# Two stages of a graph network rewritten as single phases in turns of seven blocks, with the loop-message products moved into the relation loop

## The chip, the cores and the metric

One core of one Trainium2 chip runs the whole network in one launch. The metric is device time of an execution, in microseconds. Engines: PE (TensorE, matrix products), DVE (VectorE), ACT (ScalarE), POOL (GpSimd), SP (SyncE, which issues transfers); each runs its own instructions in order and waits on semaphores.

## The reference, cut to what matters

6250 nodes with 256 features and 100,000 edges sorted by destination. Two graph attention layers (self loops only on the first 1250 nodes), then a relational layer:

```
h   = relu(layernorm(gat(x,  W1, 4 heads) + b1) * ln_g + ln_b)
x1  = layernorm(x + gat(h, W2, 1 head) + b2)
loop_message = where(in_degree > 0, x1 @ loop_weight, x1 @ evolve_loop_weight)
agg = segment_sum((x1[src] + rel_emb[etype]) @ weight_neighbor * alpha, dst)
out = layernorm(x1 + relu(agg) + loop_message)
```

`gat` is a softmax over the edges into a node, self loop included; `alpha` is exp(score)/exp(score) of one number.

## The kernel before, in words

Nodes lie in 49 blocks of 128 partitions (`NB`), edges in 782 tiles of 128; a step is one tile with one block, 16 steps make a turn (`U`), and there are 52 turns (`TURNS`). Each layer is a loop over turns: POOL gathers source rows by an indirect transfer per step, DVE makes a one-hot matrix of destinations (`hot`), PE multiplies it with the rows, DVE adds the product to the block's row of the accumulator `acc`, which stays in SBUF. Engines are ordered by semaphores alone; a phase (`k.phase()`) ends in a barrier of all engines that frees them.

Behind the first attention loop, stage 1 has two phases. `softmax_end` (line 1257) joins the self loops and divides by the denominators, in passes over all 49 blocks on DVE (lines 1322 to 1324). `gat_epilogue_1` (line 1372) then loads W2, its attention vectors and three rows (b1, ln_g, ln_b), adds b1 (line 1423), takes all statistics (`norm_factors`, line 1335) and runs `node_turns` over blocks in loops of seven (`NODE_U`): DVE normalizes and applies ln_g and ln_b (lines 1429 to 1434), ACT the relu, PE transposes (`pe_project`, line 594) and multiplies with W2 (line 605), DVE copies the transposed block out of PSUM (line 1440), ACT evacuates (lines 1465, 1467), SP stores rows of h2.

Behind the second loop, stage 2 is `softmax_end` again, during which x is loaded and POOL adds b2 in one instruction (line 1286); `gat_epilogue_2` (line 1472) adds it (line 1522), takes statistics, and per block DVE normalizes (line 1529), PE transposes and multiplies with both loop weights (512 columns) and the two score vectors, ACT reads the two messages with the factors `some` (line 1567) and the scores (lines 1569, 1570), DVE adds the messages to x1 (lines 1542, 1544), SP stores x1 rows and x1 + message.

The relation loop (`relation_steps`, line 1587): POOL gathers x1 rows with their score (line 1634), ACT makes relation one-hots (lines 1652, 1655) and exponentials (line 1660), DVE scores, weights and one-hots (lines 1700 to 1728), PE one product of 458 columns a step (line 1798), DVE adds it (line 1737). SP loads one row `dlow` a turn (line 1622). The gather of a step waits for the product 16 steps before it. The last stage (`relation_epilogue`) reads x1 + message back.

Of the kernel before, what the change touches and what calls it, by code (L numbers as in the profile page):

```python
# [109 lines left out]
def program(nc, a, out):  # L110
    with ExitStack() as top:
        k = Kernel(nc, a, out, top)
        edge_structure(k)
        first_projection(k)
        with ExitStack() as ctx:
            acc = gat_layer(k, ctx, HEADS, k.h1_d)
            gat_epilogue_1(k, acc)
        with ExitStack() as ctx:
            acc = gat_layer(k, ctx, 1, k.h2_d)
            gat_epilogue_2(k, acc, Residual(k, ctx))  # L120
        with ExitStack() as ctx:
            acc = relation_layer(k, ctx)
            relation_epilogue(k, acc)


class Kernel:


    def __init__(self, nc, a, out, ctx):
# [8 lines left out]
        self.xl_d = nc.dram_tensor("x1_and_loop_rows", (NB * P, D), F32, kind="Internal").ap()  # L138
# [17 lines left out]
        self.node_s = sb(ctx, "node_s", [P, 2 * HEADS, NB])  # L156

# [610 lines left out]
class Residual:  # L768


    def __init__(self, k, ctx):
        self.k = k
        self.x = k.sb(ctx, "x_all", [P, NB, D])
        self.b2 = k.sb(ctx, "b2_row", [P, D])

    def load(self, sp, s_zero, s_in):

        k = self.k
        sp.dma_start(self.b2[:, :], k.a["L0_gnn_b2"].partition_broadcast(P)).then_inc(s_in, 16)
        sp.dma_start(self.x[:, 0:NFULL, :], k.a["x"][0:NFULL * P, :].rearrange("(b p) d -> p b d", p=P)).then_inc(s_in, 16)  # L780
        sp.wait_ge(s_zero, 1)
        sp.dma_start(self.x[0:NLAST, NFULL, :], k.a["x"][NFULL * P:N, :]).then_inc(s_in, 16)


# [472 lines left out]
def softmax_end(k, C, acc, h_d, residual=None):  # L1257

    k.phase()
    nc, sb, sem = k.nc, k.sb, k.sem
    with ExitStack() as ctx:
        hs = sb(ctx, "h_self", [P, SELFB, D])
        e, m, z, fe, fs = (sb(ctx, n, [P, C, SELFB]) for n in ("e_self", "e_most", "none", "f_edges", "f_self"))
        other = sb(ctx, "no_loop", [P, SELFB])
        loop = sb(ctx, "loop", [P, SELFB])
        coef = sb(ctx, "coef", [P, C, NB])
        s_b2, s_xzero, s_res = sem("bias_added"), sem("residual_zeroed"), sem("residual_in")
        s_dve, s_h, s_x, s_f = sem("dve"), sem("h_in"), sem("exponents"), sem("factors")  # L1270
        first = slice(0, SELFB)
        with nc.Block() as block:

            @block.sync
            def _(sp):
                sp.dma_start(hs[:, :, :], h_d[0:SELFB * P, 0:D].rearrange("(b p) d -> p b d", p=P)).then_inc(s_h, 16)
                if residual is not None:
                    residual.load(sp, s_xzero, s_res)

            @block.gpsimd  # L1280
            def _(pool):
                if residual is not None:
                    nc.gpsimd.memset(residual.x[:, NFULL, :], 0.0).then_inc(s_xzero, 1)
                    pool.wait_ge(s_xzero, 1)
                    pool.wait_ge(s_res, 16 * 3)
                    nc.gpsimd.tensor_tensor(residual.x[:, :, :], residual.x[:, :, :],
                                            residual.b2[:, :].unsqueeze(1).to_broadcast([P, NB, D]), ALU.add).then_inc(s_b2, 1)

            @block.vector
            def _(dve):  # L1290
                link = Chain(dve, s_dve)
                v = nc.vector
                den = acc[:, :, D:D + C].rearrange("p b c -> p c b")
                top = acc[:, first, D + C:D + 2 * C].rearrange("p b c -> p c b")
                link(v.memset(other[:, :], 0.0))
                link(v.tensor_scalar(other[:, SELFB - 1:SELFB], k.iota_part[:, :], SELF - (SELFB - 1) * P - 0.5, None, ALU.is_gt))
                link(v.tensor_scalar(loop[:, :], other[:, :], -1.0, 1.0, ALU.mult, ALU.add))
                link(v.tensor_tensor(e[:, :, :], k.node_s[:, 0:C, first], k.node_s[:, HEADS:HEADS + C, first], ALU.add))
                link(v.scalar_tensor_tensor(out=e[:, :, :], in0=e[:, :, :], scalar=0.2, in1=e[:, :, :], op0=ALU.mult, op1=ALU.max))
                for c in range(C):  # L1300
                    link(v.scalar_tensor_tensor(out=e[:, c, :], in0=other[:, :], scalar=-BIG, in1=e[:, c, :],
                                                op0=ALU.mult, op1=ALU.add))
                link(v.tensor_scalar(z[:, :, :], den[:, :, first], 0.0, -BIG, ALU.is_equal, ALU.mult))
                link(v.tensor_tensor(m[:, :, :], top, z[:, :, :], ALU.add))
                link(v.tensor_tensor(z[:, :, :], m[:, :, :], e[:, :, :], ALU.max))
                link(v.tensor_tensor(m[:, :, :], m[:, :, :], z[:, :, :], ALU.subtract))
# [659 lines left out]
```

## Time and profile before

| | |
|---|---|
| time, median of 3 runs | 4017.08 us (4005.99 to 4022.32) |
| profiled execution, its own time / span | 4012.9 us / 4011.1 us |
| busy, share of span | PE 70%, DVE 71%, ACT 61%, POOL 61% |
| first attention loop, about | 131 to 1270 us |
| stage 1 | 1270 to 1428 us |
| second attention loop | 1428 to 2522 us |
| stage 2 | 2523 to 2753 us |
| relation loop | 2754 to 3816 us |

A busy share is an average over these stretches, whose limits differ; the two stages take about 390 us of the span, and POOL gathers in none of it. In the rows of the trace, a time in brackets is the engine's idle time before the instruction and what ended it; "issue" is time in which it waited for nothing that the profile shows.

### The profile page before, as it was taken

The numbers are of one execution on the slowest core, as the hardware profiler recorded it, in microseconds if no ns is written. First come the engines' busy times: TensorE is split into PE (matmuls) and PEld (weight loads), VectorE is DVE, ScalarE is ACT, GpSimd is POOL, SyncE is SP. The second block draws the span as 40 slices with busy tenths as digits, with TensorE's granted clock in tenths as the row PEclk, the third lists the DMA queues.
The fourth block names the chain that finished last, engine by engine and source line by source line (L and its number), as shares of the span: only waits on it lengthen the run. The fifth ranks groups of instructions, "written<-read, shape, count | busy, mean of one in ns | idle before, by whom it ended". The sixth has DMA issues, their size and how long they took to land. (4 is left out here: it accounts for less than half of the span.)

```text
span 4011.1 us, 79814 instructions
## 1 busy us (share of the span) xinstructions
PE 2810.3 (70%) x11878; PEld 1627.0 (41%) x11879; DVE 2845.7 (71%) x9407; ACT 2466.4 (61%) x7445; POOL 2444.7 (61%) x2515
## 2 busy tenths in 40 slices
PE   4557766777774447777788778186787777877875
PEld 1434444444442335545555445043232232323354
DVE  3467777777777966777777676656778788887835
ACT  0267888877875247777777677135666666666622
POOL 0277777777772057777777775203777777777700
PEclk8777787777777776786667886598999999999987
DMA  0644444444442145555555554223444444444421
GB/s 25 194 133 133 133 133 134 133 133 133 133 134 56 47 134 159 155 155 155 158 156 156 156 157 126 84 80 121 130 130 130 129 130 131 131 130 130 120 69 64
DMA packets 226594, 504.59 MB, mean 126 GB/s; under 512 B 63303, under 2 KB 118677, under 8 KB 226405
## 3 DMA queue, kind: packets, MB, share of 16 engines
q0 software_dynamic: 119808, 329.87, 29.8%
q1 hardware_dynamic: 99541, 166.43, 12.7%
q10 hardware_dynamic: 7056, 6.53, 0.5%
q14 instruction: 162, 1.33, 0.1%
q8 instruction: 27, 0.44, 0.0%
HBM read 469.46 MB, written 33.16 MB: 125 GB/s over the span
## 5 line engine op out<-in xcount | busy, mean ns | idle before, releaser
L949 POOL DMA_INDIRECT ring<-h_rows,idx x1664 | 1611.1, 968 | 842.6 <-issue 379.3
L1250 PE MATMUL sum<-ring,hot 128*128 128x264 f32 (+1 forms) x3328 | 1402.4, 549 | 36.1 <-ACT ring L1023 7.9
L1023 ACT ACTIVATE ring<-ring 128x64 f32<-128x64 f32 (+1 forms) x4160 | 1182.7, 364 | 2.1 <-issue 2.1
L1634 POOL DMA_INDIRECT rows<-x_rows,idx x832 | 798.3, 959 | 433.5 <-ACT idx L791 181.3
L1072 DVE TENSOR_TENSOR acc<-acc,sum 128x264 f32 (+1 forms) x1664 | 703.1, 423 | 446.3 <-PE sum L1250 417.9
L1798 PE MATMUL sum<-rows,hot 128*128 128x458 f32 x1664 | 822.8, 615 | 234.2 <-DVE hot L1728 214.6
L1250 PEld LDWEIGHTS sum<-ring,hot 128*128 128x128 f32 x3328 | 749.8, 257 | 215.7 <-issue 57.5
L1050 DVE TENSOR_SCALAR hot<-iota_row,dst_step 128x128 f32<-128x128 f32 x1664 | 498.2, 300 | 125.3 <-PE sum L1250 70.1
L1737 DVE TENSOR_TENSOR acc<-acc,sum 128x458 f32 x832 | 523.2, 629 | 37.8 <-DVE acc L1737 22.0
L1798 PEld LDWEIGHTS sum<-rows,hot 128*128 128x128 f32 x1664 | 274.9, 198 | 644.5 <-DVE hot L1728 394.5
L1652 ACT ACTIVATE distance<-iota_row,et_step 128x200 f32<-128x200 f32 x832 | 374.8, 451 | 25.6 <-issue 18.5
L1655 ACT ACTIVATE rows<-distance 128x200 f32<-128x200 f32 x832 | 308.5, 371 | 26.3
L1728 DVE TENSOR_SCALAR hot<-iota_row,dst_step,alpha 128x128 f32<-128x128 f32 x832 | 280.4, 342 | 12.0 <-issue 2.2
L988 ACT ACTIVATE es_of_batch<-ring 128x64 f32<-128x64 f32 (+1 forms) x104 | 28.2, 271 | 348.3 <-DMA ring<-h_rows,idx 348.0
L594 PE MATMUL tps<-ident,xin 128*128 128x128 f32 x490 | 89.7, 283 | 186.1 <-DVE xin L1529 89.8
L1660 ACT ACTIVATE score<-score 128x4 f32<-128x4 f32 x208 | 42.7, 205 | 276.3 <-DVE score L1704 276.3
L968 ACT ACTIVATE rel_distance<-elow,iota_part 128x2048 bf16<-128x2048 bf16 x104 | 206.6, 1986 | 0.0
L1235 PE MATMUL turned_es<-ident,es_of_batch 128*64 128x128 f32 (+1 forms) x104 | 34.8, 335 | 244.8 <-ACT es_of_batch L988 244.3
L975 ACT ACTIVATE ehot<-rel_distance 128x2048 bf16<-128x2048 bf16 x104 | 196.9, 1893 | 0.0
L994 ACT ACTIVATE ring<-exponents 128x64 f32<-128x64 f32 (+1 forms) x104 | 28.6, 275 | 228.1 <-DVE exponents L1135 228.1
L1206 PEld LDWEIGHTS vals<-dst_table,dhot 128*128 128x128 bf16 x1664 | 125.5, 108 | 99.9 <-issue 44.4
L594 PEld LDWEIGHTS tps<-ident,xin 128*128 128x128 f32 x490 | 64.6, 148 | 207.1 <-issue 171.4
(273 smaller groups left out, 2965.0 us busy)
## 6 DMA issues: line engine op xcount, KB each, us to landing
dlow<-dst_local_by_step SPq DMA_DIRECT2D x156, 512.0 KB
ring<-h_rows,idx POOLq DMA_INDIRECT x1664
elow<-relation_by_step SPq DMA_DIRECT2D x52, 512.0 KB
rows<-x_rows,idx POOLq DMA_INDIRECT x832, 2.8
h_rows<-hout ACTq DMA_DIRECT2D x49, 130.0 KB, 3.1
h_rows<-hout SPq DMA_DIRECT2D x49, 128.5 KB
x_rows<-xin SPq DMA_DIRECT2D x49, 128.5 KB
x_and_loop_rows<-x_all SPq DMA_DIRECT2D x7, 896.0 KB, 4.1
```

The lines of the kernel that those rows point to most:

```text
L949: pool.indirect_dma_start(out=ring[:, r * U + u, 0:D + C], out_offset=None, in_=rows_d, in_offset=bass.IndirectOffsetOnAxis(ap=idx[:, r * ...
L968: nc.scalar.activation(away[:, :], elow[:, :], ACT.Abs, scale=-1.0, bias=part2[:, x:x + 1]).then_inc(s_away, 1)
L1023: last = nc.scalar.activation(ring[:, slot, o], ring[:, slot, o], ACT.Copy, scale=ring[:, slot, D + c:D + c + 1])
L1050: v.tensor_scalar(hot[:, g, :], k.iota_row[:, 0:P], col(k.dst_step, j * U + g), None, ALU.is_equal).then_inc(s_hot, 1)
L1072: v.tensor_tensor(o, o, ps[u % 4][:, 0:W], ALU.add).then_inc(s_acc, 1)
L1250: nc.tensor.matmul(ps[u % 4][:, 0:W], hot[:, u, :], ring[:, r * U + u, :], start=True, stop=True).then_inc(s_mm, 1)
L1634: pool.indirect_dma_start(out=rows[:, u, 0:D + 1], out_offset=None, in_=k.x1_d, in_offset=bass.IndirectOffsetOnAxis(ap=idx[:, u:u + 1], ax ...
L1652: nc.scalar.activation(away[:, u % 2, :], k.iota_row[:, 0:REL], ACT.Abs, scale=-1.0, bias=col(k.et_step, n)).then_inc(s_away, 1)
L1655: nc.scalar.activation(rows[:, u, ONE_HOT:ONES], away[:, u % 2, :], ACT.Relu, scale=-1.0, bias=1.0).then_inc(s_rel, 1)
L1728: nc.vector.tensor_scalar(hot[:, u, :], k.iota_row[:, 0:P], col(k.dst_step, n), alpha[:, u // QS, u % QS:u % QS + 1], ALU.is_equal, ALU.mu ...
L1737: nc.vector.tensor_tensor(o, o, ps[u % 4][:, 0:W], ALU.add).then_inc(s_acc, 1)
L1798: nc.tensor.matmul(ps[u % 4][:, 0:W], hot[:, u, :], rows[:, u, :], start=True, stop=True).then_inc(s_mm, 1)
```

## The change

In stage 1, one phase replaces two. A class `SelfLoops` holds the factor computation that `softmax_end` had (the same small DVE instructions, two exponentials on ACT). DVE then runs `finish(i)` for a turn of seven blocks (factor product, self-loop rows in the first two turns, b1, statistics, variance), one turn ahead of the turn that it normalizes. All node blocks are written out, without loops. ACT applies ln_g, ln_b and the relu while it copies the transposed block out of PSUM, with one number of each partition as scale and bias.

In stage 2 likewise; x is loaded in two halves with the self-loop rows between them, POOL adds b2 in seven instructions of seven blocks each, and one scalar_tensor_tensor a block joins acc times factor and x. ACT copies the transposed x1 out of PSUM; it is stored to a new DRAM tensor `xt_d`, and PE multiplies only with the two score vectors. The rows 49 to 51 of `xt_d` get a copy of block 48; `some` is kept for the whole kernel, zero for them.

In the relation loop, turn i handles block i: SP loads the turned block, PE multiplies it with both loop weights at steps 0 to 3, ACT reads one message at step 10, DVE joins both at step 12, SP stores the sum. The identity is added to the loop weights at the loop's start, so that the sum holds x1. `relation_epilogue` reads the first 49 blocks as before.

```diff
-        self.xl_d = nc.dram_tensor("x1_and_loop_rows", (NB * P, D), F32, kind="Internal").ap()
+        self.xl_d = nc.dram_tensor("x1_and_loop_rows", (TURNS * P, D), F32, kind="Internal").ap()
+        self.xt_d = nc.dram_tensor("x1_turned", (TURNS * P, D), F32, kind="Internal").ap()
...
+                with nc.allow_non_contiguous_dma(reason="one number of each partition"):
+                    for m, n in enumerate(("L0_gnn_ln_g", "L0_gnn_ln_b")):
+                        for c in range(2):
+                            sp.dma_start(affine[:, m, c:c + 1], k.a[n][c * P:(c + 1) * P].rearrange("(p o) -> p o", o=1)).then_inc(s_w, 16)
...
+                def finish(i):
+                    lo, hi = i * NODE_U, (i + 1) * NODE_U
+                    x = split_heads(acc[:, lo:hi, 0:D], C)
+                    link(v.tensor_tensor(x, x, loops.by_head(loops.coef, lo, hi), ALU.mult))
+                    if lo < SELFB:
+                        top = min(hi, SELFB)
+                        h = split_heads(hs[:, lo:top, :], C)
+                        link(v.tensor_tensor(h, h, loops.by_head(loops.fs, lo, top), ALU.mult))
+                        link(v.tensor_tensor(acc[:, lo:top, 0:D], acc[:, lo:top, 0:D], hs[:, lo:top, :], ALU.add))
+                    link(v.tensor_tensor(acc[:, lo:hi, 0:D], acc[:, lo:hi, 0:D],
+                                         b1[:, :].unsqueeze(1).to_broadcast([P, NODE_U, D]), ALU.add))
+                    for n in range(lo, hi):
+                        link(v.bn_stats(stats[:, n, :], acc[:, n, 0:D]))
+                    variance(k, link, stats, mean, rstd, lo, hi).then_inc(s_var, 1)
+
+                finish(0)
+                for i in range(NODE_TURNS):
+                    lo, hi = i * NODE_U, (i + 1) * NODE_U
+                    if i + 1 < NODE_TURNS:
+                        finish(i + 1)
+                    dve.wait_ge(s_var, i + 1)
+                    dve.wait_ge(s_root, i + 1)
+                    link(v.reciprocal(rstd[:, lo:hi], rstd[:, lo:hi]))
+                    for n in range(lo, hi):
+                        after(dve, s_tp, n - NODE_U + 1)
+                        v.tensor_scalar(y[:, n % NODE_U, :], acc[:, n, 0:D], mean[:, n:n + 1], rstd[:, n:n + 1],
+                                        ALU.subtract, ALU.mult).then_inc(s_y, 1)
...
+                root(0)
+                for n in range(NB):
+                    if n % NODE_U == 0 and n // NODE_U + 1 < NODE_TURNS:
+                        root(n // NODE_U + 1)
+                    act.wait_ge(s_tp, n + 1)
+                    after(act, s_mm, n - 1)
+                    for c in range(2):
+                        nc.scalar.activation(xt[n % 2][:, c, :], tps[n % 2][:, c, :], ACT.Relu, scale=affine[:, 0, c:c + 1],
+                                             bias=affine[:, 1, c:c + 1]).then_inc(s_xt, 1)
+                    if n:
+                        read(n - 1)
...
+                for n in range(NB):
+                    u = n % NODE_U
+                    sp.wait_ge(s_xt, n + 1)
+                    for row in [n] + (list(range(NB, TURNS)) if n == NB - 1 else []):
+                        sp.dma_start(rows_of(k.xt_d, row), xt[n % 4][:, :, :].rearrange("p c n -> p (c n)")).then_inc(s_xst[n % 4], 16)
+                    sp.wait_ge(s_sc, 2 * n + 1)
+                    sp.dma_start(rows_of(k.x1_d, n), xin[:, u, :]).then_inc(s_st[u], 16)
...
+                for i in range(NODE_TURNS):
+                    o = x[:, i * NODE_U:(i + 1) * NODE_U, :]
+                    nc.gpsimd.tensor_tensor(o, o, b2[:, :].unsqueeze(1).to_broadcast([P, NODE_U, D]), ALU.add).then_inc(s_b2, 1)
...
+                    dve.wait_ge(s_b2, i + 1)
+                    for n in range(lo, hi):
+                        link(v.scalar_tensor_tensor(out=x[:, n, :], in0=acc[:, n, 0:D], scalar=loops.coef[:, 0, n:n + 1],
+                                                    in1=x[:, n, :], op0=ALU.mult, op1=ALU.add))
+                        if n < SELFB:
+                            if n == 0:
+                                dve.wait_ge(s_h, 16)
+                            link(v.scalar_tensor_tensor(out=x[:, n, :], in0=hs[:, n, :], scalar=loops.fs[:, 0, n:n + 1],
+                                                        in1=x[:, n, :], op0=ALU.mult, op1=ALU.add))
...
+                        after(dve, s_tp, n - NODE_U + 1)
+                        after(dve, s_st[u], 16 * (n // NODE_U))
+                        v.tensor_scalar(xin[:, u, 0:D], x[:, n, :], mean[:, n:n + 1], rstd[:, n:n + 1],
+                                        ALU.subtract, ALU.mult).then_inc(s_x, 1)
...
+                def scores(n):
+                    act.wait_ge(s_mm, n + 1)
+                    nc.scalar.activation(xin[:, n % NODE_U, D:D + 1], ops[n % 2][:, 0:1], ACT.Copy).then_inc(s_sc, 1)
+                    nc.scalar.activation(k.node_s[:, HEADS, n:n + 1], ops[n % 2][:, 1:2], ACT.Copy).then_inc(s_sc, 1)
...
+                    act.wait_ge(s_tp, n + 1)
+                    after(act, s_mm, n - 3)
+                    after(act, s_xst[n % 4], 16 * (n // 4))
+                    nc.scalar.activation(xt[n % 4][:, :, :], tps[n % 2][:, :, :], ACT.Copy).then_inc(s_xt, 1)
+                    if n:
+                        scores(n - 1)
...
+                def turned(i):
+                    after(sp, s_msg, 2 * i)
+                    sp.dma_start(xt[:, :, :].rearrange("p c n -> p (c n)"), rows_of(k.xt_d, i)).then_inc(s_xt, 16)
+
+                def store(i):
+                    sp.wait_ge(s_xl, i + 1)
+                    sp.dma_start(rows_of(k.xl_d, i), xl[:, :]).then_inc(s_xst, 16)
+
+                def body(i):
+                    low(i)
+                    if not isinstance(i, int) or i >= 1:
+                        turned(i - 1)
+                    if not isinstance(i, int) or i >= 2:
+                        store(i - 2)
...
+                        if u == 10:
+                            act.wait_ge(s_msg, 2 * i + 1)
+                            after(act, s_xl, i)
+                            settled(act, k.passed)
+                            nc.scalar.activation(mix[:, :], msg[0][:, 0:D], ACT.Copy, scale=col(k.some[:, 0, :], i)).then_inc(s_mix, 1)
...
+                dve.wait_ge(s_wl, 32)
+                for m in range(2):
+                    for c in range(2):
+                        o = wl[:, c, m * D + c * P:m * D + (c + 1) * P]
+                        nc.vector.tensor_tensor(o, o, k.ident[:, :], ALU.add).then_inc(s_own, 1)
...
+                        if u == 12:
+                            dve.wait_ge(s_msg, 2 * i + 2)
+                            dve.wait_ge(s_mix, i + 1)
+                            after(dve, s_xst, 16 * i)
+                            settled(dve, k.passed)
+                            nc.vector.scalar_tensor_tensor(out=xl[:, :], in0=msg[1][:, 0:D], scalar=col(k.some[:, 1, :], i),
+                                                           in1=mix[:, :], op0=ALU.mult, op1=ALU.add).then_inc(s_xl, 1)
...
+                        if u <= 3:
+                            m, c = u // 2, u % 2
+                            if u == 0:
+                                pe.wait_ge(s_own, 4)
+                                pe.wait_ge(s_xt, 16 * (i + 1))
+                                after(pe, s_xl, i)
+                            last = nc.tensor.matmul(msg[m][:, 0:D], xt[:, c, :], wl[:, c, m * D:(m + 1) * D],
+                                                    start=(c == 0), stop=(c == 1))
+                            if c == 1:
+                                last.then_inc(s_msg, 1)
```

## Rows read from the trace of the kernel before

**Rows 1.** Busy time by stretch: start:end, length, busy us (instructions) of each engine, clock, DMA.
```profile
1298.00:1428.00 130.00, 66.95 (x294) 47.21 (x294) 109.14 (x259) 39.12 (x149) 0.00 (x0) 0.80 0.17 57
...
2577.00:2753.00 176.00, 122.46 (x490) 69.57 (x490) 108.10 (x256) 48.56 (x198) 0.00 (x0) 0.89 0.23 76
...
2754.90:3808.00 1053.10, 817.23 (x2479) 313.23 (x2479) 845.53 (x2634) 698.30 (x1970) 797.48 (x832) 0.95 0.46 130
```

**Rows 2.** Timeline of stage 1: start, length, engine, line, operation, shapes, [idle before].
```profile
1270.85 0.07 DVE L1295 MEMSET no_loop<- 128x10 f32 x1 [1.09 <-PEq L172]
...
1277.75 3.43 DVE L1322 TENSOR_TENSOR acc<-acc,coef 128x3136 f32<-128x3136 f32 x1
...
1306.20 0.69 DVE L1420 TENSOR_TENSOR w_times_a<-w2x,a_rows 128x512 f32<-128x512 f32 x1 [8.35 <-DMA affine<-in_L_gnn_ln_b_dram]
...
1309.09 13.23 DVE L1423 TENSOR_TENSOR acc<-acc,affine 128x12544 f32<-128x12544 f32 x1
1322.78 16.09 DVE L1342 BATCH_NORM_STATS2 stats<-acc  x49 [0.46 <-DVE acc L1423]
...
1341.98 0.43 DVE L1432 TENSOR_TENSOR normed<-normed,affine 128x256 f32<-128x256 f32 x1
...
1423.99 0.17 ACT L1467 ACTIVATE node_s<-ops 128x2 f32<-128x2 f32 x1
...
1429.55 0.94 POOL L949 DMA_INDIRECT ring<-h_rows,idx  x1 [194.93 <-ACT idx L958]
```

**Rows 3.** Timeline of stage 2.
```profile
2523.21 0.07 DVE L1295 MEMSET no_loop<- 128x10 f32 x1 [1.10 <-PEq L172]
...
2524.32 0.17 DVE L1303 TENSOR_SCALAR none<-acc 128x10 f32<-128x10 f32 x1
...
2550.40 26.58 POOL L1286 TENSOR_TENSOR x_all<-x_all,b_row 128x12544 f32<-128x12544 f32 x1 [26.95 <-DMA x_all<-in_x_dram]
...
2610.68 1.06 DVE L1529 TENSOR_SCALAR xin<-x_all,mean,rstd 128x256 f32<-128x256 f32 x3
2611.94 0.42 DVE L1536 COPY xt<-tps 128x256 f32<-128x256 f32 x1 [0.20 <-PE tps L594]
...
2748.76 0.40 SPq L623 DMA_DIRECT2D x_and_loop_rows<-x_all  x1
2753.79 41.80 SPq L1622 DMA_DIRECT2D dlow<-dst_local_by_step  x4
```

**Rows 4.** Timeline of the first projection: PE's transposes of four blocks.
```profile
109.47 0.64 PE L594 MATMUL tps<-ident,xin 128*128 128x128 f32 x2
...
111.66 0.63 PE L594 MATMUL tps<-ident,xin 128*128 128x128 f32 x2
...
115.51 0.38 PE L594 MATMUL tps<-ident,xin 128*128 128x128 f32 x2
...
116.62 0.38 PE L594 MATMUL tps<-ident,xin 128*128 128x128 f32 x2
```

**Rows 5.** Groups of instructions: count, busy us, mean ns of one, idle before.
```profile
L605 PE MATMUL ops<-w_neighbour,last_step 128*128 128x256 f32 x112 | 30.5, 396 | 15.7 <-DVE last_step L1902 15.7
...
L1567 ACT ACTIVATE loop_messages<-ops,has_edges 128x256 f32<-128x256 f32 x98 | 41.1, 470 | 90.8 <-PE ops L605 90.8
```

**Rows 6.** Gathers of line 1634 (min/median/max ns), and waits: us, times, longest.
```profile
L1634 POOL DMA_INDIRECT rows<-x_rows,idx x832: 942/946/1480, 2754.9 to 3807.8; - x167
...
POOL rows L1634 <- PE sum L1798: 71.9, 228, 2.7
...
DVE score L1700 <- DMA rows<-x_rows,idx: 96.0, 127, 2.0
```

**Rows 7.** Lines 438 and 457: durations min/median/max ns, first and last start.
```profile
L438 POOL MEMSET first_t<- x1: 1281/1281/1281, 29.3 to 29.3; 128x896 bf16 x1
...
L457 DVE TENSOR_SCALAR begun<-iota_row,first_of_tile x7: 634/642/1306, 28.8 to 33.8; 112x832 bf16<-112x832 f32 x7
```

**Rows 8.** Transfers by line: count, KB each, median us from issue to landing.
```profile
h_rows<-hout ACTq DMA_DIRECT2D x49, 130.0 KB, 3.1
```

More of the change, by code:

```diff
@@ L156, in __init__ @@
         self.node_s = sb(ctx, "node_s", [P, 2 * HEADS, NB])
+        self.some = sb(ctx, "has_edges", [P, 2, TURNS])
     def sb(self, ctx, name, shape, dt=F32):
@@ new lines, in split_heads, with variance @@
+def split_heads(x, C):
+    return x.rearrange("p b (c e) -> p b c e", c=C)
+def variance(k, link, stats, mean, rstd, lo, hi):
+    v = k.nc.vector
+    me, ve, mo, vo = (stats[:, lo:hi, q] for q in (1, 2, 4, 5))
+    mean, rstd = mean[:, lo:hi], rstd[:, lo:hi]
+    link(v.tensor_tensor(mean, me, mo, ALU.subtract))
+    link(v.tensor_tensor(mean, mean, mean, ALU.mult))
+    link(v.tensor_tensor(rstd, ve, vo, ALU.add))
+    link(v.tensor_scalar(rstd, rstd, 1.0 / D, EPS, ALU.mult, ALU.add))
+    link(v.scalar_tensor_tensor(out=rstd, in0=mean, scalar=0.25, in1=rstd, op0=ALU.mult, op1=ALU.add))
+    link(v.tensor_tensor(mean, me, mo, ALU.add))
+    return v.tensor_scalar(mean, mean, 0.5, None, ALU.mult)
@@ L1554, in _ @@
+                turn_block(0)
+                for n in range(NB):
+                    if n + 1 < NB:
+                        turn_block(n + 1)
+                    pe.wait_ge(s_xt, n + 1)
+                    after(pe, s_sc, 2 * (n - 1))
+                    for c in range(2):
+                        last = nc.tensor.matmul(ops[n % 2][:, 0:2], xt[n % 4][:, c, :], k.w_score[:, c, :], start=(c == 0), stop=(c == 1))
+                    last.then_inc(s_mm, 1)
             @block.scalar
             def _(act):
-                act.wait_ge(s_var, NB + 1)
@@ L1574 @@
+                scores(NB - 1)
 ONE_HOT = D + 1
@@ L1622, in body @@
                     sp.dma_start(dlow[:, :], src.rearrange("s e -> (s e)").partition_broadcast(P)).then_inc(s_dlow, 16)
-                turns(sp, TURNS, body)
+                def turned(i):
[10 more added lines that the diff above has]
+                        store(i - 2)
+                low(0)
+                for m, n in enumerate(("L1_gnn_loop_weight", "L1_gnn_evolve_loop_weight")):
+                    sp.dma_start(wl[:, :, m * D:(m + 1) * D], k.a[n].rearrange("(c p) n -> p c n", p=P)).then_inc(s_wl, 16)
+                body(1)
+                with loop(sp, 2, TURNS) as i:
+                    body(i)
+                turned(TURNS - 1)
+                store(TURNS - 2)
+                store(TURNS - 1)
+                sp.wait_ge(s_xst, 16 * TURNS)
             @block.gpsimd
```

361 lines of the change are left out of this document (159 added, 202 removed).

## The prediction

> **What bounds the kernel now.** I read the window table first, because a span of 4011.1 us with no engine over 71% busy means stages with different limits. In the two stages behind the attention loops [rows 1] VectorE (DVE) is busy 109.14 of 130 us in the first and 108.10 of 176 us in the second, GpSimd (POOL) not at all. The reader should see there that these stages are DVE passes with pauses, not PE work. Then the timeline of each stage, to see what the passes are. Stage 1 [rows 2] runs from 1270.85 to the last read of ScalarE (ACT) at 1423.99 + 0.17, 153.3 us; inside it DVE idles 8.35 us for loads that a second phase issues late, adds a bias over all blocks in 13.23 us, takes statistics in 16.09 us, and only then normalizes the first block. Stage 2 [rows 3] runs from 2523.21 to its last store at 2748.76, 225.6 us; the residual is added on POOL from 2550.40 for 26.58 us with DVE waiting, and 137 of the 176 us behind it are a loop over 49 blocks at 2.8 us each. Last the relation loop: 832 gathers of 946 ns with 0.30 us between them on POOL fill 1053 us, 20.25 us a turn of 16, and POOL waits for a product over 0.30 us only at the start, 2.7 us at most [rows 1, 6]; PE has 817, DVE 846 and ACT 698 us of work in those 1053. It is paced by POOL's issue, so work added on the others is free until it reaches the turn.
>
> **Unit costs.** A linked DVE instruction costs its duration plus 0.03 us (four of 0.69 us take 2.89 [rows 2]). So a two-input instruction of 128x256 costs 0.46, one statistics instruction 0.41 + 0.03 = 0.44 (unlinked pitch 16.09/49 = 0.33, the same as for the norm, whose three take 1.06, thus also 0.41 long [rows 2, 3]), a small one 0.20, a norm 0.325 unlinked. A seven-block multiply with factors is 1792/3136 x 3.43 = 1.96, a seven-block add 1792/12544 x 13.23 = 1.89.
>
> **Stage 1.** One phase: a barrier and the late load wait go. The factor chain stays, 6.9 us (1270.85 to 1277.75). Nine loads are now issued at its start; I let them cost 2.7 us beyond the chain (between 0 and the 8.35 of before), then the two weight products 2.9. One turn of `finish` is 1.99 + 1.92 + 7 x 0.44 + 7 x 0.20 = 8.4; the self loops add 3.9 to turn 0 and 1.7 to turn 1. Normalizing a turn is 0.2 + 7 x 0.325 = 2.5. The g and b products and the copies from PSUM leave DVE for ACT, which then has two affine reads, an evacuation and a small copy a block, some 1.0 us by estimate from the 0.47 us of a 128x256 read [rows 5], 7 a turn: hidden beside DVE's 10.9. PE does a block in 1.11 us at the high of its two clocks (starts 115.51 and 116.62) and 2.19 at the low one (109.47 and 111.66) [rows 4]; a burst of seven is 7.8 to 15.4 us. In the first projection it began low and rose while busy without a gap, so a burst that overruns the turn works itself faster: I take DVE as the bound and 9.7 for a burst. Sum: 6.9 + 2.7 + 2.9 + 12.3 + 12.6 + 5 x 10.9 + 2.5 + 8.7 of PE and ACT behind the last norm = 103.1; gain **50.2**. What follows the last read (5.4 us to the first gather at 1429.55 [rows 2]) is as before.
>
> **Stage 2.** x arrives as before, its bytes are the same; POOL now adds the bias in seven pieces of 3.8 us, so DVE may begin at 2554.2, 31.0 us in, and the passes over 49 blocks (0.27 us a block each) become pairs of linked instructions: 0.46 + 0.44 a block, 7.7 a turn with its variance, 10.9 for turn 0 and 9.1 for turn 1 with the self loops.
>
> Two waits are new. (a) While POOL adds pieces 2 to 7 (22.8 us), DVE's first `finish` runs beside it. The trace shows one such place [rows 7]: DVE's TENSOR_SCALAR over 832 takes 0.64 us, but up to 1.31 while POOL runs memsets of 1.28. One waits out the other's instruction. Here POOL's instruction is 3.8 us and seven are queued without a wait between them, so each of DVE's scalar_tensor_tensor instructions waits for a piece: five pass by 2579, and `finish(0)` ends at 2586.9 instead of 2565.1. I take 21.8; it may be 0 (both run freely), and if only the stretch of those rows (factor 2.0) held, 11. The Trainium skill (SBUF — State Buffer, Who interferes with whom) has the rule for this: a VectorE instruction with two SBUF inputs and a GpSimd one that reads SBUF exclude each other for the whole instruction. By that rule (a) costs the 21.8 taken and the sum stays 3890; the trace agrees in kind only, for its DVE instruction has one input.
>
> (b) The seventh norm of a turn (n = 13, 20, ...) waits until the store of block n - 7 has landed. That store waits for ACT's `scores`, which ACT runs only behind the next block's copy, and that block is the first of this turn. So from the turn's first norm: 1.26 us to the copy's start [rows 3], 0.42 for it, 0.4 for the two-column product and the score (estimate from those rows), 3.1 for the store's way [rows 8]: 5.2, where the seventh norm could start at 2.0. It costs 3.2 in six turns, and `finish` of the next turn is queued behind it; 0 if the landing were hidden, 4.2 with a landing one us longer.
>
> Sum: 31.0 + 21.8 + 10.9 + (9.1 + 2.5) + 5 x (7.7 + 2.5 + 3.2) + (2.5 + 3.2) + 3.8 for the last turned block, its four stores on SP and the x1 store = 151.8; gain **73.8**. SP issues two stores a block instead of one, 0.85 us, and four turned buffers with 3.1 us landings give about 1.1 us a block: 7.7 a turn, hidden beside DVE's 13.4. The old loop messages, two reads on ACT, two adds on DVE and four 512-column passes on PE a block, vanish from the stage with no cost left in it.
>
> **Relation loop.** A turn gets four 256-column products, eight passes on PE: 3.2 us by the mean of 396 ns [rows 5], about 2.0 by the pitch at the high clock [rows 4]; one 0.47 us read on ACT, one 0.46 us instruction on DVE, and on SP two more transfers of 128 KB behind dlow's. Per turn PE rises from 15.7 to at most 18.9, DVE from 16.3 to 16.7, ACT from 13.4 to 13.9, all below 20.25. The turned block is asked for a turn ahead, the store has a turn to land. DVE's new wait at u = 12 is for an ACT instruction six steps ahead of it, and `score_sum` behind it now waits 96.0 us in all for rows to land [rows 6]: that idle time covers it. I take 0; bounds 0 and 4.1 a turn. The start gets four small adds on DVE behind the loop weights' load: 1.5 us (1.0 to 4) ahead of the first product.
>
> **Sum.** 50.2 + 73.8 - 1.5 = 122.5 off the profiled execution's own 4012.9: **3890 us**. The median of the runs shown is 4017.08, 4.2 above that execution; I leave the difference to the range.
>
> **Rivals.** *A, no exclusion:* POOL and DVE run side by side and (a) costs nothing: 3890 - 21.8 = 3869. For it: the pair in rows 7 is of other kinds. Against: one of that pair is held up. *B, the cover in the loop leaks:* DVE's new instruction and its register and semaphore work, 0.6 us, is not absorbed by the waits for rows: 52 x 0.6 = 31, 3921. Against: POOL, not DVE, is the pace. *C, PE is the bound of stage 1:* its clock falls in each pause between bursts and it stays at 2.19 us a block: 15.4 instead of 10.9 a turn, seven times, 31 more: 3921. Against: such a PE has no pauses, and busy stretches rose to the high clock [rows 4]. *D, slower than before:* the loop stops being paced by the gathers, because PE's products at u = 0 to 3, ACT's read and DVE's join stand in one chain with the 16 one-hot products: 3.2 + 0.47 + 0.46 = 4.1 us on all 52 turns is 213: 4103. It decides from 122.5/52 = 2.4 us a turn on. For it: PE and DVE already alternate; against it: 4.5 us a turn of PE are idle (1053 less 817, over 52), and the code puts the first of the products ahead of PE's wait for the turn's first one-hot.
>
> **Chances.** Forecast 0.46 (its own range 3878 to 3905, from the load wait, the burst and the landing), A 0.24, B 0.13, C 0.11, D 0.06. Range 3855 to 3930: it takes in A with a load wait of 0, B and C; D is left out. About 0.5%, 20 us, is what a measurement of this kernel can tell from no change: faster 0.94, within it 0.02, slower 0.04.
>
> **What would show it.** Stage 1 as one stretch of about 103 us with DVE busy almost throughout, its turns 10.9 apart; PE in bursts of 8 to 11 us. In stage 2, about five scalar_tensor_tensor instructions inside POOL's seven pieces and the rest after them; the seventh norm of each turn 5 us behind the first, with the x1 store's landing in between, turns 13.4 apart. In the loop gathers still 1.25 us apart with a turn of 20.3. Wrong would be: a turn of 21 or more (B, D), bursts of 15 us back to back (C), `finish(0)` done by 2566 in the old count (A), or DVE waiting in stage 1 for the four element-wise affine loads by more than 8 us.

## The result, and the profile after

3899.65 us median (3896.61 to 3904.37, 4 runs) against 4013.47 us of the kernel before in the same comparison (4005.99 to 4022.32, 4 runs): a ratio of 0.9717, 95% interval 0.9693 to 0.9741, faster. The profiled execution has a span of 3894.8 us and so lies 116.3 below the one before; 122.5 were forecast.

The page after: span, busy times, granted clocks:

```profile
span 3894.8 us, 79602 instructions
...
PE 2807.7 (72%) x12098; PEld 1697.1 (44%) x12099; DVE 2794.8 (72%) x9329; ACT 2486.0 (64%) x7509; POOL 2452.2 (63%) x2521
...
PEclk9777677777778766676876786757999999999987
```

In the columns of [rows 1]: stage 1 up to the first gather behind it, stage 2 likewise, first to last gather of the relation loop, and what follows:

```profile
1270.86:1385.80 114.94, 62.39 (x294) 48.44 (x294) 89.92 (x205) 60.52 (x211) 0.00 (x0) 0.81 0.23 74
...
2482.16:2644.50 162.34, 58.93 (x294) 57.98 (x294) 100.71 (x240) 34.21 (x160) 28.57 (x8) 0.51 0.40 131
2644.60:3697.10 1052.50, 861.57 (x2890) 377.51 (x2891) 863.86 (x2682) 712.44 (x2018) 795.71 (x832) 0.99 0.50 143
3697.10:3894.80 197.70, 125.58 (x623) 101.81 (x622) 100.63 (x287) 48.33 (x110) 1.43 (x2) 0.82 0.22 70
```

Counted so, the kernel before has 158.7, 231.7, 1052.9 and 203.3 us: gains of 43.8, 69.3, 0.4 and 5.6. The second attention loop, which is not changed, took 2.7 us more.

Stage 1 after (start, length, engine, line, operation, and in brackets the idle time before it and what ended it):

```profile
1279.73 0.69 DVE L1399 TENSOR_TENSOR w_times_a<-w2x,a_rows 128x512 f32<-128x512 f32 x1 [2.12 <-DMA affine<-in_L_gnn_ln_b_dram]
...
1308.53 2.02 DVE L1408 TENSOR_TENSOR acc<-acc,coef 128x1792 f32<-128x1792 f32 x1
...
1319.69 2.01 DVE L1408 TENSOR_TENSOR acc<-acc,coef 128x1792 f32<-128x1792 f32 x1
...
1362.00 2.35 DVE L1430 TENSOR_SCALAR normed<-acc,mean,rstd 128x256 f32<-128x256 f32 x7
...
1364.50 1.11 DVE L1430 TENSOR_SCALAR normed<-acc,mean,rstd 128x256 f32<-128x256 f32 x3
...
1369.95 0.41 DVE L1430 TENSOR_SCALAR normed<-acc,mean,rstd 128x256 f32<-128x256 f32 x1 [0.75 <-PE tps L1441]
...
1380.72 0.17 ACT L1468 ACTIVATE node_s<-ops 128x2 f32<-128x2 f32 x1
```

One stretch of DVE work, as forecast: the late load wait of 8.35 us [rows 2] is now 2.1 (up to 1279.73), a turn is 11.15 us (1308.53 to 1319.69), and nothing stands between the turns. The end is another matter. The norms of turn 5 (1362.00) and of turn 6 (1364.50) follow each other directly, since the last `finish` lies ahead of both; fourteen blocks then stand in a row on PE and ACT, the last norms wait 0.75 to 0.80 us each for a transpose, and ACT's last read is at 1380.72.

Stage 2 after, POOL's seven pieces and DVE beside them, then the norms of a turn, the seventh apart:

```profile
2509.41 28.34 POOL L1537 TENSOR_TENSOR x_all<-x_all,b_row 128x1792 f32<-128x1792 f32 x7 [27.03 <-DMA x_all<-in_x_dram]
...
2513.50 4.06 DVE L1553 SCALAR_TENSOR_TENSOR x_all<-acc,coef,x_all 128x256 f32<-128x256 f32 x1 [26.52 <-POOL x_all L1537]
2517.59 4.06 DVE L1558 SCALAR_TENSOR_TENSOR x_all<-h_self,f_self,x_all 128x256 f32<-128x256 f32 x1
2521.69 0.43 DVE L1560 BATCH_NORM_STATS2 stats<-x_all 128x6 f32<-128x256 f32 x1
...
2538.53 0.48 DVE L1553 SCALAR_TENSOR_TENSOR x_all<-acc,coef,x_all 128x256 f32<-128x256 f32 x1
...
2545.84 0.48 DVE L1553 SCALAR_TENSOR_TENSOR x_all<-acc,coef,x_all 128x256 f32<-128x256 f32 x1
...
2566.48 2.03 DVE L1575 TENSOR_SCALAR xin<-x_all,mean,rstd 128x256 f32<-128x256 f32 x6
2570.75 0.41 DVE L1575 TENSOR_SCALAR xin<-x_all,mean,rstd 128x256 f32<-128x256 f32 x1 [2.25 <-DMA x_rows<-xin]
```

The instruction that adds the sums takes 4.06 us under POOL's adds and 0.48 at 2538.53, when they are done, while the one-input statistics between them take 0.43 in both places. Six two-input instructions passed while POOL worked through its 28.34 us. The norm at 2570.75 has 2.25 us of idle time ahead of it, ended by the landing of an x1 store: the new wait of the seventh norm. The end has the same shape as that of stage 1:

```profile
2620.61 2.03 DVE L1575 TENSOR_SCALAR xin<-x_all,mean,rstd 128x256 f32<-128x256 f32 x6
...
2633.41 0.41 DVE L1575 TENSOR_SCALAR xin<-x_all,mean,rstd 128x256 f32<-128x256 f32 x1 [0.79 <-DMA x_rows<-xin]
...
2640.22 0.45 SPq L1523 DMA_DIRECT2D x_rows<-xin  x1
```

The relation loop: gathers (min/median/max ns, first and last start), then the one-hot products and the moved products (count, busy us, mean ns of one, idle before):

```profile
L1714 POOL DMA_INDIRECT rows<-x_rows,idx x832: 943/949/1485, 2644.6 to 3697.1; - x167
...
L1905 PE MATMUL sum<-rows,hot 128*128 128x458 f32 x1664 | 801.7, 584 | 175.5 <-DVE hot L1818 148.9
...
L1896 PE MATMUL message<-loop_weights,x_turned_block 128*128 128x256 f32 x416 | 125.5, 384 | 11.6 <-DVE rows L1779 11.0
```

The gathers' pace is that of [rows 6]; the one-hot products have a mean of 584 ns where the page before has 615.

### The profile page after: what moved, and what is told of

Read it like the earlier page. It is cut to its first block and busy times, and to the rows that moved or that the text cites. A ratio compares the mean times of both kernels' runs of the same rounds, so it can differ in the third digit from the quotient of the medians.

```text
span 3894.8 us, 79602 instructions
## 1 busy us (share of the span) xinstructions
PE 2807.7 (72%) x12098; PEld 1697.1 (44%) x12099; DVE 2794.8 (72%) x9329; ACT 2486.0 (64%) x7509; POOL 2452.2 (63%) x2521
## 5 line engine op out<-in xcount | busy, mean ns | idle before, releaser
L1235 PE MATMUL sum<-ring,hot 128*128 128x264 f32 (+1 forms) x3328 | 1421.2, 556 | 31.0 <-issue 5.5
L1905 PE MATMUL sum<-rows,hot 128*128 128x458 f32 x1664 | 801.7, 584 | 175.5 <-DVE hot L1818 148.9
L1235 PEld LDWEIGHTS sum<-ring,hot 128*128 128x128 f32 x3328 | 764.7, 262 | 216.4 <-issue 51.7
L1905 PEld LDWEIGHTS sum<-rows,hot 128*128 128x128 f32 x1664 | 261.9, 189 | 482.4 <-DVE hot L1818 356.0
L1732 ACT ACTIVATE distance<-iota_row,et_step 128x200 f32<-128x200 f32 x832 | 374.3, 450 | 28.1 <-issue 20.5
L1896 PE MATMUL message<-loop_weights,x_turned_block 128*128 128x256 f32 x416 | 125.5, 384 | 11.6 <-DVE rows L1779 11.0
L1220 PEld LDWEIGHTS turned_es<-ident,es_of_batch 128*64 128x64 f32 (+1 forms) x104 | 11.2, 108 | 262.4 <-issue 261.2
```

The lines of the kernel that those rows point to most:

```text
L1235: nc.tensor.matmul(ps[u % 4][:, 0:W], hot[:, u, :], ring[:, r * U + u, :], start=True, stop=True).then_inc(s_mm, 1)
L1732: nc.scalar.activation(away[:, u % 2, :], k.iota_row[:, 0:REL], ACT.Abs, scale=-1.0, bias=col(k.et_step, n)).then_inc(s_away, 1)
L1905: nc.tensor.matmul(ps[u % 4][:, 0:W], hot[:, u, :], rows[:, u, :], start=True, stop=True).then_inc(s_mm, 1)
```

## The experiments

The kernel before has medians of 4005.89 us (runs 1 to 4), 4007.66 (5 to 8) and 4009.95 (9 and 10) beside them. Medians and stretches of all runs, in us, each stretch as above:

| kernel | median | ratio to before | stage 1 | stage 2 | relation loop | behind it |
|---|---|---|---|---|---|---|
| the change | 3899.65 | 0.9717 | 114.9 | 162.4 | 1052.5 | 197.7 |
| e1_norm_among | 3883.37 | 0.9693 | 112.2 | 159.8 | 1050.3 | 199.4 |
| e2_blocks_on_pool | 3884.79 | 0.9697 | 115.7 | 156.1 | 1049.0 | 199.5 |
| e3_bias_early | 3867.27 | 0.9654 | 117.2 | 138.3 | 1047.5 | 201.0 |
| e4_slots14 | 3880.34 | 0.9684 | 116.1 | 151.4 | 1050.6 | 198.9 |
| e5_no_messages | 3889.47 | 0.9702 | 115.9 | 162.0 | 1049.1 | 200.6 |
| e6_products2 | 3894.10 | 0.9707 | 116.6 | 162.0 | 1054.8 | 201.4 |
| e7_products4 | 3954.06 | 0.9865 | 114.8 | 162.6 | 1111.9 | 203.3 |
| e8_old_stage1 | 3934.24 | 0.9813 | 158.9 | 162.4 | 1050.1 | 200.5 |
| e9_after_again | 3890.16 | 0.9702 | 117.1 | 161.7 | 1052.8 | 199.1 |
| e10_all_three | 3854.53 | 0.9608 | 114.5 | 126.2 | 1054.0 | 202.4 |

Where an edit leaves a stretch alone, that column shows how much it differs between executions: stage 1 114.8 to 117.2, stage 2 161.7 to 162.6, the relation loop 1047.5 to 1054.0. The verdicts below go by the stretch.

**The end of the stages.** The norms of turn 5 go among the last `finish` (the same in both stages):

```diff
-                    if i + 1 < NODE_TURNS:
-                        finish(i + 1)
+                    if i == NODE_TURNS - 2:
+                        invert(i)
+                        finish(i + 1, norm)   # norm(n - 7) ahead of each block's statistics
+                        continue
...
+                    if n == (NODE_TURNS - 2) * NODE_U + 4:   # on ACT
+                        root(NODE_TURNS - 1)
```

> In both stages the seven norms of turn 5 stand among the instructions of the last finish instead of behind it, one ahead of each block's statistics; DVE does the same work in the same total. Theory (each stage ends with fourteen blocks of PE and ACT in a row at about 1.18 us, because the norms of turns 5 and 6 follow each other directly): turn 5's burst starts some 8 us earlier, only the last seven blocks stand behind the last norm: stage 1 ends 4.5 us earlier (between 4 and 7), stage 2 ends 6 us earlier (4 to 7), the whole near 3889 where the changed kernel has 3899.65. Rival (DVE's last norm sets the end and the tail behind it is PE and ACT at one burst whatever the order): both stages end where they do now, within 1 us.

Stage 1 came to 112.2 us, 2.6 below the lowest without this edit, stage 2 to 159.8, 1.9 below; less than expected in both. ACT's last read in stage 1, then its last root in stage 2:

```profile
1379.69 0.17 ACT L1480 ACTIVATE node_s<-ops 128x2 f32<-128x2 f32 x1
...
2618.97 0.21 ACT L1630 ACTIVATE rstd<-rstd 128x7 f32<-128x7 f32 x1 [3.49 <-DVE mean L1347]
```

Stage 1 begins at 1272.74 here. Its last turn's norms begin at +94.5 us, 0.9 later than in the changed kernel, and its last read still moved from +109.9 to +106.9: the row of blocks at 1.18 us each ends the stage, not the last norm. The size was put too high: turn 5's first norm comes at +86.5 and not at +91.1, 4.6 us earlier where 8 were expected, and meets the burst of turn 4. How large the gain in stage 1 is stays open, for the last experiment has the same stage 1 and took 114.5 us; there the last norms begin at +97.3, 3.7 us later than in the changed kernel, and the last read is at +109.8, level with it. In stage 2 the experiment's own edit lost part: ACT asks for the last root too early and waits 3.49 us, with blocks of turn 5 behind it.

**POOL's adds, one block at a time.**

```diff
-                for i in range(NODE_TURNS):
-                    o = x[:, i * NODE_U:(i + 1) * NODE_U, :]
-                    nc.gpsimd.tensor_tensor(o, o, b2[...], ALU.add).then_inc(s_b2, 1)
+                for n in range(NB):
+                    nc.gpsimd.tensor_tensor(x[:, n, :], x[:, n, :], b2[:, :], ALU.add).then_inc(s_b2, 1)
...
-                    dve.wait_ge(s_b2, i + 1)
+                    dve.wait_ge(s_b2, NODE_U * (i + 1))
```

> POOL adds the bias in 49 instructions of one block instead of seven of seven blocks; DVE still begins a turn when its seven blocks are added. Theory (a two-input DVE instruction and POOL's add exclude each other for the whole of one instruction): each scalar_tensor_tensor waits at most one block's add, about 0.55 us, so the longest of them under POOL is about 1.05 us instead of 4.06, finish(0) takes about 16 us instead of 32.3, and stage 2 is some 13 us shorter (10 to 17); the whole near 3886. Rival 1 (POOL has the memory by a share of time and not by instruction): the scalar_tensor_tensor instructions stay as slow in sum, finish(0) stays at 30 us or more, no change. Rival 2 (one-block adds cost POOL much more each, over 0.9 us): POOL's end moves from 28 to over 45 us behind x's arrival and most of the gain is gone, -5 to +5 us.

Stage 2 is 6.3 us shorter, half of what was expected. POOL's line (min/median/max ns) and DVE beside it:

```profile
L1536 POOL TENSOR_TENSOR x_all<-x_all,b_row x49: 713/722/904, 2504.1 to 2540.8; 128x256 f32<-128x256 f32 x49
...
2509.92 0.83 DVE L1557 SCALAR_TENSOR_TENSOR x_all<-h_self,f_self,x_all 128x256 f32<-128x256 f32 x1
2510.78 0.43 DVE L1559 BATCH_NORM_STATS2 stats<-x_all 128x6 f32<-128x256 f32 x1
2511.24 1.05 DVE L1552 SCALAR_TENSOR_TENSOR x_all<-acc,coef,x_all 128x256 f32<-128x256 f32 x1
...
2527.19 0.65 DVE L1344 TENSOR_SCALAR rstd<-rstd 128x7 f32<-128x7 f32 x1
...
2529.79 1.02 DVE L1552 SCALAR_TENSOR_TENSOR x_all<-acc,coef,x_all 128x256 f32<-128x256 f32 x1
```

The two-input instructions fell from 4.06 to 0.83 and 1.05 us: the wait follows the length of POOL's instruction, as exclusion by instruction says and a share of time does not. `finish(0)` takes 20.7 us (2509.05 to 2529.79) instead of 32.3. The rest went to POOL's one-block add, 722 ns and not 550, by which POOL ends 37.6 instead of 28.3 us behind x's arrival (the second rival, in part), and to the variance instructions, 0.65 instead of 0.17 us under POOL, a TENSOR_SCALAR with one input among them; the statistics stay at 0.43.

**No add on POOL.** DVE multiplies the sums by their factors and adds the bias while it waits for x:

```diff
+                for n in range(NB):      # ahead of x's landing
+                    link(v.scalar_tensor_tensor(out=acc[:, n, 0:D], in0=acc[:, n, 0:D], scalar=loops.coef[:, 0, n:n + 1],
+                                                in1=b2[:, :], op0=ALU.mult, op1=ALU.add))
...
-                        link(v.scalar_tensor_tensor(out=x[:, n, :], ...))
+                        link(v.tensor_tensor(x[:, n, :], x[:, n, :], acc[:, n, 0:D], ALU.add))
```

> POOL has no add; DVE forms factor times sum plus bias for all 49 blocks in the 26.5 us in which it waits for x, and behind x's arrival only adds x, two inputs as before. Theory (exclusion costs the 21.8 us taken for it, and POOL's first piece 4.1 more): 49 instructions of 0.51 us from about 2487 end near 2512, some 3 us behind x's arrival; finish(0) then takes 10.5 us free of POOL and ends near 2523 on the old count, 22 to 24 us earlier: the whole near 3877. Rival (what held DVE in finish(0) was not POOL but the memory or the new shape itself): finish(0) stays at 30 us, and the whole is 3900 less the 4 us of the first piece.

Stage 2 is 24.1 us shorter (162.4 to 138.3), at the upper end of the theory. The first block behind the wait, and the first of the next turn:

```profile
2507.81 0.42 DVE L1552 TENSOR_TENSOR x_all<-x_all,acc 128x256 f32<-128x256 f32 x1
2508.27 0.48 DVE L1556 SCALAR_TENSOR_TENSOR x_all<-h_self,f_self,x_all 128x256 f32<-128x256 f32 x1
...
2519.20 0.42 DVE L1552 TENSOR_TENSOR x_all<-x_all,acc 128x256 f32<-128x256 f32 x1
```

0.42 and 0.48 us for two-input instructions of the shapes that had 4.06: with POOL idle nothing holds them. `finish(0)` takes 11.4 us (2507.81 to 2519.20, where the next turn begins) instead of 32.3, 20.9 less. Of these, 0.4 us are seven instructions of 0.42 in the place of 0.48 us, so (a) is about 20.5; the rest of the gain is an earlier start and the same 0.06 us in the other blocks.

**Fourteen slots.** `xin`, its semaphores and the wait on stored blocks go by n % 14 instead of n % 7:

```diff
-        xin = sb(ctx, "xin", [P, NODE_U, D + 1])
+        xin = sb(ctx, "xin", [P, 2 * NODE_U, D + 1])
...
-                        after(dve, s_st[u], 16 * (n // NODE_U))
+                        after(dve, s_st[u], 16 * (n // X))       # X = 14, u = n % X
```

> Stage 2's normed blocks get fourteen slots instead of seven, so a norm waits for the store of the block fourteen before it. Theory (the seventh norm of each turn waits 2.3 to 3.5 us for the store of the block seven before, and that block's score is read behind the next block's copy): these waits go, turns are 10.0 to 10.4 us instead of 13.0 to 14.2, stage 2 is about 16 us shorter (14 to 18); the whole near 3884. Rival (PE and ACT at the low clock take 8.2 us and more a turn, and the two stores a block on SP's queue are as long as the turn, so another wait comes in the place): turns of 12 or more, stage 2 shorter by under 7 us.

Seven norms in a row, twice:

```profile
2562.95 2.36 DVE L1576 TENSOR_SCALAR xin<-x_all,mean,rstd 128x256 f32<-128x256 f32 x7
...
2573.62 2.35 DVE L1576 TENSOR_SCALAR xin<-x_all,mean,rstd 128x256 f32<-128x256 f32 x7
```

No wait inside the seven, and a turn of 10.67 us; nothing took the wait's place, but stage 2 gained 11.0 us and not 16. The four waits that stand ahead of turn 5's first norm are 2.25, 2.90, 2.50 and 3.45 us in the changed kernel, 11.1 in sum. The waits behind it stand beside the row of fourteen blocks and cost nothing.

**The moved products, left out.** No load, product, read, join or store of the loop messages in the relation loop; the last stage loads the turned blocks in their place, the same bytes, so the output lacks the messages:

```diff
-                        if u <= 3:
...
-                            last = nc.tensor.matmul(msg[m][:, 0:D], xt[:, c, :], wl[:, c, m * D:(m + 1) * D],
-                                                    start=(c == 0), stop=(c == 1))
...
```

> The relation loop has no loop messages: no loads of turned blocks, no four products a turn, no read on ACT, no join on DVE, no store; the last stage loads the turned blocks in the place of the messages, the same bytes, so this part is left out of the output. Theory (the loop is paced by POOL's gathers, 1.25 us each, and all that was moved into it is covered): first to last gather stays at 1052.5 us within 2, gathers 1.25 us apart. If the products keep PE's granted clock up (0.99 in the loop against 0.95 before), it falls back towards 0.95, the one-hot products go from 584 back to about 615 ns, and the way from the last gather to the end goes from 197.7 back towards 203: the whole 0 to 6 us slower than the changed kernel though it does less. Rival (the moved work leaks into the loop): 52 turns each 0.3 us or more shorter, the whole 15 us or more faster. Rival for the last 5.6 us: they differ from one execution to the next, and stay near 198 here.

```profile
2640.60:3689.70 1049.10, 810.01 (x2474) 308.54 (x2474) 846.89 (x2630) 696.22 (x1966) 793.64 (x832) 0.96 0.46 131
...
L1875 PE MATMUL sum<-rows,hot 128*128 128x458 f32 x1664 | 818.1, 611 | 235.0 <-DVE hot L1805 216.7
```

The loop takes 1049.1 us, 3.4 less than in the changed kernel's first profile, where 2 were allowed for; the eight kernels with the messages once (the change, e1 to e4, e8 to e10) have 1047.5 to 1054.0, with a mean of 1050.9. What was moved in costs under 0.1 us a turn. The granted clock falls to 0.96 and the one-hot products go back to 611 ns, as expected; the whole is level with the changed kernel beside runs 9 and 10 (3890.16), and the 200.6 us behind the last gather lie within the scatter of that column.

**The moved products, twice and four times** (the output's messages are doubled and quadrupled):

```diff
-                            last = nc.tensor.matmul(msg[m][:, 0:D], ..., start=(c == 0), stop=(c == 1))
+                            for r in range(2):     # 4 in the other kernel
+                                last = nc.tensor.matmul(msg[m][:, 0:D], ..., start=(c == 0 and r == 0), stop=(c == 1 and r == 1))
```

> Each of the four loop-message products of a turn is done twice. By PE's busy time of 862 us in 1053 a turn has 3.7 us free; four products more are 2.4 us by their mean of 384 ns a pass: all of it is covered, no change of the loop within 0.2 us a turn (10 us in all). Rival (the products stand in the chain from the one-hot products to the gathers, whatever PE's share of busy time): 52 x 2.4 = 125 us slower.

> Each of the four products is done four times, 12 products or 24 passes more a turn: 7.2 us by their mean of 384 ns, where 3.7 us of PE a turn are idle. Theory (cover ends where PE's busy time reaches the gathers' turn): about 3.5 us a turn slower, 180 us in all, and POOL waits for products. If the passes run at the pitch of the high clock, about 0.25 us, they are 6 us: 2.3 a turn, 120 us. Rival (PE's idle time is larger than the view says): no change.

Twice: 1054.8 us, 0.8 above the highest with single products. Four times: 1111.9, 59.4 more than in the changed kernel, 1.14 us a turn. The loop's window, two neighbouring PE groups, and a gather behind them:

```profile
2634.70:3746.60 1111.90, 1074.07 (x4117) 623.21 (x4118) 843.34 (x2675) 710.02 (x2016) 792.67 (x832) 0.99 0.47 135
...
3211.25 1.89 PE L1897 MATMUL message<-loop_weights,x_turned_block 128*128 128x256 f32 x8
3212.98 0.93 PE L1906 MATMUL sum<-rows,hot 128*128 128x458 f32 x2
...
3219.69 0.94 POOL L1714 DMA_INDIRECT rows<-x_rows,idx  x1 [1.55 <-PE sum L1906]
```

Eight passes take 1.73 us (3211.25 to 3212.98), so 24 more are 5.2 us a turn; with 1.14 of them seen, some 4.0 found cover (an estimate from this one point). PE is then busy 1074 of 1112 us and POOL waits for products, 1.55 us at the gather shown; over the loop these waits are 125.3 us in sum, against 66.7 in the changed kernel, about the 59.4 that the loop is longer. The gathers alone are no longer the pace. The expectation took a pass at 0.25 to 0.38 us and so came out two to three times too high.

**Stage 1 as before.** The old `softmax_end` and `gat_epilogue_1`, the rest changed.

> Stage 1 is as it was before the change, the rest is changed. Theory (the parts add up, each in its own stretch): 43.8 us slower than the changed kernel, near 3943, with stage 1 at 158.7 us from its start to the first gather and stage 2 at 162.4 as in the changed kernel. Rival (the stages act on each other, by the clock or the DMA queues): stage 2 or a loop behind it moves by more than 5 us.

```profile
1270.33:1429.20 158.87, 67.18 (x294) 47.47 (x294) 136.09 (x299) 40.13 (x156) 0.00 (x0) 0.75 0.17 56
2522.40:2684.80 162.40, 59.39 (x294) 57.91 (x294) 101.05 (x240) 33.99 (x160) 28.56 (x9) 0.50 0.40 131
```

Stage 1 is back at 158.9 us and stage 2 has its 162.4: the parts add up, each in its own stretch. The whole, 3934.24 us, is 44.1 above the 3890.16 of the changed kernel beside runs 9 and 10.

**The change again, and three edits together.**

> The changed kernel as it is, again, beside the next one. In its first profile the way from the last gather to the end is 197.7 us, against 203.3 in the kernel before and 198.9 to 203.3 in the experiments so far. Theory (that 5.6 us is not the change's but one execution's): it lies between 198 and 203 here, and stage 1 near 115 to 117, stage 2 near 162, the relation loop near 1050. Rival (the change shortens the end): 197 to 198 again.

199.1 us behind the last gather. The ten experiments have 198.9 to 203.3 there, the kernel before 203.3; the 5.6 us of the first profile cannot be told from that scatter.

> Three edits together: the norms of turn 5 among the last finish, the bias added by DVE while x loads, and fourteen slots; in stage 2 the last square root is asked for behind turn 5's blocks on ACT, where in the first experiment ACT stood 3.5 us in wait for it. If the parts add up: stage 1 about 3 us shorter (112 to 113), stage 2 162.4 - 24.0 - 11.0 - 6 = 121 us (119 to 125), the whole 43 to 46 us below the changed kernel on the same chip, near 3848. Rival (with POOL's pieces gone, another wait, for x's landing or for the stores on SP's queue, takes a part back): stage 2 at 128 us or more.

3854.53 us, faster than both kernels and 35.6 below the changed kernel beside it, where 43 to 46 were expected; stage 2 is 126.2 us, between theory and rival, and stage 1 is 114.5, where 112 to 113 were expected. The last root of stage 1, then turn 5's last norm and the last root of stage 2:

```profile
1366.36 0.20 DVE L1426 RECIPROCAL rstd<-rstd 128x7 f32<-128x7 f32 x1 [3.55 <-ACT rstd L1473]
...
2576.60 0.41 DVE L1588 TENSOR_SCALAR xin<-x_all,mean,rstd 128x256 f32<-128x256 f32 x1
...
2584.15 0.20 DVE L1582 RECIPROCAL rstd<-rstd 128x7 f32<-128x7 f32 x1 [4.90 <-ACT rstd L1629]
```

In stage 2 the root is 4.90 us late: asked for behind turn 5's blocks, it comes when ACT has worked through them. In stage 1, where it stands between them as in the first experiment, DVE waits 3.55 us for it; in that experiment it waited 0.82. Here ACT reached it at +96.8 us, there at +93.9; the granted clock in the 12 us ahead of turn 5's first norm was 0.72 here and 1.00 there. A place for stage 2's root between those of the two kernels was not tried.

## Why the prediction was right, and where it was not

By its own steps, profiled execution against forecast, in us:

| step | forecast | measured |
|---|---|---|
| stage 1 up to turn 5's first norm (1270.86 to 1362.00) | 89.4 | 91.1 |
| stage 1 from there to the last read | 13.7 | 18.9 |
| stage 2 up to the first `finish` (2482.16 to 2513.50) | 31.0 | 31.3 |
| (a) and `finish(0)` (to 2545.84) | 32.7 | 32.3 |
| turns up to turn 5's first norm (to 2620.61), with (b) | 72.9 | 74.8 |
| from there to the last store | 15.2 | 19.6 |
| between the stages' ends and the first gathers, against before | 0 | -2.3 |
| second attention loop | 0 | +2.7 |
| relation loop with its start | +1.5 | -0.4 |
| behind the last gather | 0 | -5.6 |

- **What bounds the stages** was right: DVE without a pause but for the waits named. Stage 1's load wait was 2.1 (2.7 forecast), its turn 11.15 (10.9); linked instructions cost a little more than the unit costs said, 0.48 + 0.43 + 0.06 a block in stage 2 where 0.90 was taken.
- **(a), the exclusion, was right in cause and size:** 32.3 against 32.7. Six two-input instructions passed under the pieces, not five. e3 puts (a) at about 20.5 where 21.8 was taken. The Trainium skill (SBUF — State Buffer, Who interferes with whom) was weighed for this; the trace and e2 agree that the wait is for the whole of POOL's instruction, and also with its line that `tensor_scalar` can take both ports: 0.65 us instead of 0.17 in e2. Rival A, no exclusion, is refuted, and so is the stretch by a factor of 2.0 that would have cost 11.
- **(b) was right as a wait and sized right per turn** (2.25 to 3.45, 3.2 forecast), but it was put on the path six times. e4 shows that four waits count, 11.0 us; in the last turns it stands beside PE's row of blocks.
- **The end of each stage is the step that failed.** The prediction let one burst of seven blocks follow the last norm (8.7 us; 3.8 in stage 2, behind waits of 3.2). The order `finish(i + 1)`, `norm(i)` puts the norms of turns 5 and 6 back to back, so fourteen blocks remain at 1.18 and 1.17 us: 5.2 and 4.4 us more. The two stages gained 110.8 us, 13.2 less than the 124.0 forecast; 9.6 of it are this. e1 showed the row of blocks as what ends stage 1, and the last experiment bears it out: later norms, the same end.
- **The relation loop costs nothing measurable:** e5 and e6 confirm it, and e7 puts the place where rival D begins at some 4.0 us of PE work a turn beyond what was moved in. Rival B, a leak of 0.6 us a turn, would be 31 us; e5 shows under 5. Rival C, PE at its low clock as the bound of stage 1: the turns ran at granted clocks of 0.78 to 1.00, 1.00 in most (2.4 GHz throughout), with PE busy 8.4 of 11.15 us.

The total came out nearer than its parts: against 13.2 us lost in the stages, the last four rows are 7.1 us better than forecast in that execution. That is luck and no part of the mechanism: 5.6 of it lie behind the last gather, where the same code took 198.9 to 203.3 us in the ten experiments, and 1.9 in the relation loop, where it took 1047.5 to 1054.0.

## What to carry to other kernels

In a pipeline that prepares turn i + 1 ahead of finishing turn i, count the last two turns by the engine that comes last: the first engine's last step is not where the end begins. Adds put on POOL beside DVE cost DVE here up to one whole POOL instruction for each of its two-input instructions (in all 4.06 us beside pieces of 4.13, and 0.83 to 1.05 beside 0.72, where 0.48 is its own time); look first for idle time of DVE ahead of the data (26 us here), then for smaller pieces. Before work is moved into a loop that another engine paces, price it by repeating it there: here twice cost nothing measurable, and four times went past the end of the cover.

## What the runs showed of the hardware that was not expected

- With more work on PE, PE's other work was faster. In the relation loop the granted clock is 0.95 and 0.96 without the moved products and 0.99 with them (1.00 is 2.4 GHz); the one-hot products have a mean of 615 and 611 ns without, 584 with, 580 with twice and 572 with four times the products. PE's busy time rose by only 44 us (817 to 862) for 125.5 us of new matmul time. The one-hot products' own busy time fell by 21 (822.8 to 801.7); how the rest divides was not taken apart.
- A POOL add has a cost of its own beside its length: 26.58 us for 12544 columns [rows 3] and 3.96 for 1792, the first piece, with DVE idle, are 2.1 ns a column and 0.19 us more; at 256 columns that makes 0.73, and e2 has a median of 0.722.
- In the rows of fourteen blocks the pace is nearly the same at both clocks, 1.18 us a block in stage 1 at 1.00 and 1.17 in stage 2 at 0.50 (1.2 GHz), and for different reasons. Twelve to fifteen us of each row, in the columns of [rows 1]:

```profile
1364.15:1379.23 15.08, 15.04 (x76) 11.86 (x74) 3.08 (x9) 14.56 (x53) 0.00 (x0) 1.00 0.31 106
2625.00:2637.00 12.00, 12.00 (x64) 12.00 (x62) 3.42 (x9) 6.22 (x31) 0.00 (x0) 0.50 0.66 224
```

In stage 1 both PE (15.04 us) and ACT (14.56) are busy almost throughout, and in this stretch ACT has no wait on record; the prediction had put ACT's work at 1.0 us a block by estimate, and it is 1.14. Which of the two sets the pace was not taken apart. In stage 2 PE is busy all the time at its low clock, while ACT is busy for half of it and waits in each block 0.29 us for the transposes and 0.26 for the product: there it is PE's own work.
